# Layer 1's gate scan on eight cores: row parts kept in SBUF instead of DRAM, third sequence's loads asked for in the next stage

**Profiler page.** How to read it: one execution, slowest core, us unless ns; L and a number is a source line. 1 busy time by engine, 2 the same in 40 slices (tenths; PEclk the granted TensorE clock), 3 DMA queues, 4 the chain that set the end, 5 groups by cost and what they waited for, 6 DMA issues and landing times. The chain is left out here.

```text
span 1678.3 us, 26702 instructions; the slowest of 8 cores (1659.0 to 1678.3 us)
## 1 busy us (share of the span) xinstructions
PE 1441.4 (86%) x9608; PEld 953.6 (57%) x9608; DVE 1258.9 (75%) x2289; ACT 935.0 (56%) x1482; POOL 498.7 (30%) x634
## 2 busy tenths in 40 slices
PE   8899988899999969959997569997886799765698
PEld 5777777355443324428884348885434587444455
DVE  4888788699799979967767548887897866575643
ACT  4556566577477768877743434443863343266231
POOL 4656574000000000004563028886373001004000
PEclk7777799899999989979999879998997899998799
DMA  6431221334335545578876869882600000000000
GB/s 191 141 125 52 62 64 51 126 139 163 131 120 176 178 169 179 179 232 276 288 259 219 274 151 202 201 202 60 238 1 26 14 14 2 0 1 25 1 1 26
DMA packets 105987, 208.15 MB, mean 124 GB/s; under 512 B 13184, under 2 KB 50944, under 8 KB 104832
## 3 DMA queue, kind: packets, MB, share of 16 engines
q1 hardware_dynamic: 105856, 206.44, 40.3%
HBM read 132.94 MB, written 73.40 MB: 123 GB/s over the span
## 5 line engine op out<-in xcount | busy, mean ns | idle before, releaser
L1104 PE MATMUL q4b_ps_u<-X,wuT_high 128*128 128x512 f16 x384 | 115.8, 384 | 6.1 <-PEq L72 2.4
L1104 PE MATMUL q4a_ps_g<-X,wgT_high 128*128 128x512 f16 x384 | 114.2, 379 | 1.2 <-ACT X L1202 1.2
L1104 PE MATMUL q4c_ps_u<-X,wuT_high 128*128 128x512 f16 x384 | 114.2, 379 | 0.8 <-PEq L72 0.8
L1667 PE MATMUL q4d_ps_d<-wdT_high,uq 128*128 128x256 f16 x384 | 66.7, 279 | 17.1 <-DVE uq L1612 17.1
L2208 ACT ACTIVATE mlstm_E<-mlstm_ps_a 128x512 f32<-128x512 f32 x96 | 57.2, 596 | 32.5 <-PE mlstm_ps_a L2147 18.3
L319 PE MATMUL att_ps_o<-uq 128*128 128x256 f16 x384 | 56.3, 306 | 20.5 <-issue 20.5
L1104 PE MATMUL q4b_ps_u<-X,wuT_low 128*128 128x512 f16 x192 | 73.4, 382 | 0.0
L1104 PE MATMUL q4a_ps_g<-X,wgT_low 128*128 128x512 f16 x192 | 72.8, 379 | 0.0
L1104 PE MATMUL q4c_ps_u<-X,wuT_low 128*128 128x512 f16 x192 | 72.8, 379 | 0.0
L517 POOL TENSOR_TENSOR uq<-uq 128x512 f16<-128x512 f32 x32 | 40.6, 1270 | 98.5 <-PE att_ps_v L319 89.0
L1104 PEld LDWEIGHTS q4b_ps_u<-X,wuT_high 128*128 128x128 f16 x384 | 35.1, 98 | 60.7 <-DVE umax L1353 19.8
(11 more groups left out here) (712 smaller groups left out, 4553.2 us busy)
## 6 DMA issues: line engine op xcount, KB each, us to landing
memory_keys<-ctx_parts SPq DMA_DIRECT2D x64, 256.0 KB, 4.2
units<-q4a_gate SPq DMA_DIRECT2D x24, 512.0 KB, 2.6
q4b_gate<-units SPq DMA_DIRECT2D x24, 512.0 KB, 4.4
units<-q4b_gate SPq DMA_DIRECT2D x24, 512.0 KB, 5.0
q4c_prod<-units SPq DMA_DIRECT2D x24, 512.0 KB, 4.5
units<-q4c_prod SPq DMA_DIRECT2D x24, 512.0 KB, 5.3
q4d_o<-units SPq DMA_DIRECT2D x24, 512.0 KB, 7.6
values<-q4d_vp SPq DMA_DIRECT2D x32, 260.0 KB, 4.7
```

Source lines behind the costliest of these rows:

```text
L1104: mm = nc.tensor.matmul(out[:, b * TB:(b + 1) * TB], weights[:, h * H0 + j * P:h * H0 + (j + 1) * P], xp[:, (part * DH + h) * TB:(part * D ...
L1667: mm = nc.tensor.matmul(ps_d[c % BANKS][:, j * D:(j + 1) * D], part_of(c * HQ4 + h // 2, o)[:, h % 2 * TB + j * P:h % 2 * TB + (j + 1) * P ...
```

**Timings so far.**

| what | value |
|---|---|
| time, median of three runs | 1675.06 us |
| span of the profiled execution (slowest core, core 4) | 1678.3 us |
| spans of the 8 cores in it | 1659.0 to 1678.3 us |
| PE busy / DVE busy / ACT busy | 86% / 75% / 56% of the span |
| scan's four gate loads asked for | 957.27 to 959.24 us |
| keys of one sequence, two loads | 256 KB each, 4.5 us to landing (median, 940 to 1010 us) |
| queries of one sequence, two loads | 128 KB each, 4.7 us |
| values of one sequence | 260 KB, 4.5 us |
| stores of the parts of a and of m | 192 KB each, 9.4 and 10.1 us |
| loads of a sequence's rows, `AT` and `MV` | 6 KB each |
| last exponent matmul of the mLSTM stage begins | 1150.6 us |

**Task.**

```python
log_fg = jax.nn.log_sigmoid(fg)
cs = jnp.cumsum(log_fg, axis=2)
cs_shift = jnp.concatenate([jnp.zeros_like(cs[:, :, :1]), cs[:, :, :-1]], axis=2)
logfg_mat = cs - jnp.swapaxes(cs_shift, -2, -1)
logfg_mat = jnp.where(ltr, logfg_mat, -jnp.inf)
log_D = logfg_mat + jnp.swapaxes(ig, -2, -1)
max_log_D = jnp.max(log_D, axis=-1, keepdims=True)
D = jnp.exp(log_D - max_log_D)
qk = jnp.einsum('bhsd,bhtd->bhst', qh, kh / math.sqrt(DH))
C = qk * D
sum_C_abs = jnp.abs(jnp.sum(C, axis=-1, keepdims=True))
normaliser = jnp.maximum(sum_C_abs, jnp.exp(-max_log_D))
C_norm = C / (normaliser + EPS)
h = jnp.einsum('bhst,bhtd->bhsd', C_norm, vh)
```

**Modification.** The parts of a and m get buffers that outlive the stage, and no DRAM copy is made. A sequence's rows of `AT` are copied from the 4 partitions of its heads by one DMA, and its rows of `MV` by three, one for each part; so a sequence's rows take four requests instead of two. Before the stage ends, the loads of two sequences are asked for instead of three; those of the third are asked for in the mLSTM stage, behind the rows of sequences 1 and 2.

```diff
@@ -1689,10 +1689,10 @@
         R = self.R
         self.gi, self.gf, self.li, self.lf, self.f, self.e, self.cs, self.a, self.m, self.ra, self.rm, self.ones = (
             ph.sb(f"scan_{n}", [R, S]) for n in ("gi", "gf", "li", "lf", "f", "e", "cs", "a", "m", "ra", "rm", "ones"))
-        self.ap, self.mp = (ph.sb(f"scan_{n}", [R, 3 * S], BF16) for n in ("a_parts", "m_parts"))
+        self.ap, self.mp = k.ap, k.mp
         self.Bi, self.Bf, self.warm = (ph.sb(f"scan_{n}", [R, 1]) for n in ("bi", "bf", "warm"))
-        self.f_loaded, self.i_loaded, self.step, self.acts, self.turned, self.stored, self.a_part, self.a_rest, self.m_part, self.m_rest = (
-            ph.sem(f"scan_{n}") for n in ("f_loaded", "i_loaded", "dve_step", "act_step", "turned", "stored", "a_part", "a_rest", "m_part",
+        self.f_loaded, self.i_loaded, self.step, self.acts, self.turned, self.a_part, self.a_rest, self.m_part, self.m_rest = (
+            ph.sem(f"scan_{n}") for n in ("f_loaded", "i_loaded", "dve_step", "act_step", "turned", "a_part", "a_rest", "m_part",
                                           "m_rest"))
 
     def third(self, t, i):
@@ -1708,13 +1708,6 @@
 
         for at, dst, sem in ((1, self.gf, self.f_loaded), (3, self.lf, self.f_loaded), (0, self.gi, self.i_loaded), (2, self.li, self.i_loaded)):
             sp.dma_start(dst[:, :], self.k.gD[:, at * NH1:(at + 1) * NH1, :]).then_inc(sem, 16)
-
-    def store(self, sp):
-
-        sp.wait_ge(self.a_part, 3)
-        sp.dma_start(self.k.aD, self.ap[:, :]).then_inc(self.stored, 16)
-        sp.wait_ge(self.m_part, 3)
-        sp.dma_start(self.k.mD, self.mp[:, :]).then_inc(self.stored, 16)
 
     def part(self, act, out, i, src, ready, value, sem, scale):
 
@@ -1869,9 +1862,10 @@
     def arguments(self, sp, n):
 
         k, i, rows = self.k, n % RING1, slice(n * NH1, (n + 1) * NH1)
-        sp.dma_start(k.AT[i][0:3 * NH1, :], k.aD[rows, :].rearrange("h (r s) -> (h r) s", r=3)).then_inc(self.am_loaded[i], 16)
-        sp.dma_start(k.MV[i][3 * NH1:3 * NH1 + 3, :].rearrange("r (h s) -> r h s", h=NH1),
-                     k.mD[rows, :].rearrange("h (r s) -> r h s", r=3)).then_inc(self.am_loaded[i], 16)
+        sp.dma_start(k.AT[i][0:3 * NH1, :], k.ap[rows, :].rearrange("h (r s) -> h r s", r=3)).then_inc(self.am_loaded[i], 16)
+        for r in range(3):
+            sp.dma_start(k.MV[i][3 * NH1 + r:3 * NH1 + r + 1, :].rearrange("o (h s) -> o h s", h=NH1),
+                         k.mp[rows, r * S:(r + 1) * S]).then_inc(self.am_loaded[i], 16)
 
     def keys(self, sp, n, half):
 
@@ -1946,13 +1940,13 @@
                 for i in range(RING):
                     sp.wait_ge(stored[i], 32 * (k.NB // RING))
                 scan.load(sp)
-                for n in range(RING1):
+                for n in range(RING1 - 1):
                     for half in range(2):
                         memory.keys(sp, n, half)
                         memory.queries(sp, n, half)
                     memory.values(sp, n)
-                scan.store(sp)
-                sp.wait_ge(scan.stored, 32)
+                sp.wait_ge(scan.a_part, 3)
+                sp.wait_ge(scan.m_part, 3)
                 sp.wait_ge(rows_step, ROWS)
                 memory.arguments(sp, 0)
 
@@ -2117,7 +2111,7 @@
                 for n in range(1, NB):
                     wait(sp, a_done, (n - RING1 + 1) * U)
                     memory.arguments(sp, n)
-                    if n < RING1:
+                    if n < RING1 - 1:
                         continue
                     wait(sp, qk_done, (n - RING1 + 1) * U)
                     for half in range(2):
@@ -2131,7 +2125,7 @@
                 def arguments(n, u):
                     i, at = n % RING1, n * U + u
                     if u == 0:
-                        pe.wait_ge(am_loaded[i], 32 * (n // RING1 + 1))
+                        pe.wait_ge(am_loaded[i], 64 * (n // RING1 + 1))
                     wait(pe, e_ready, at - 1)
                     ps = ps_a[at % 2]
                     heads = k.MV[i][:, :].rearrange("p (a o s) -> p o a s", a=2, o=2)
@@ -3933,13 +3927,13 @@
     R = k.NB * NH1
     k.xpD = nc.dram_tensor("x_parts", (k.NB, P, 2 * DH * S), F16, kind="Internal").ap()
     k.gD = nc.dram_tensor("gate_sums", (k.NB, 4 * NH1, S), F32, kind="Internal").ap()
-    k.aD, k.mD = (nc.dram_tensor(n, (R, 3 * S), BF16, kind="Internal").ap() for n in ("gate_a", "gate_m"))
     with ExitStack() as ctx:
         sb = lambda n, s, d=F32: ctx.enter_context(nc.sbuf_tensor(n, s, d))
         k.floorT = sb("floorT", [P, SC * R])
         k.AT = [sb(f"AT{i}", [P, S], BF16) for i in range(RING1)]
         k.MV = [sb(f"MV{i}", [P, NH1 * S], BF16) for i in range(RING1)]
         k.later, k.bigI = sb("later1", [P, P], BF16), sb("bigI1", [P, P], BF16)
+        k.ap, k.mp = (sb(f"gate_{n}", [R, 3 * S], BF16) for n in ("a_parts", "m_parts"))
         memory, ints = MemoryLoads(k, sb), WeightIntegers(k, sb, q8)
         phase_gate_projections(k, a["L1_gw"], a["L1_bi"], a["L1_bf"], memory, ints)
         phase_mlstm(k, 1, a["L1_ow"], memory, ints)
```

**After the run.** Run time went up by 1.0%.

The changed kernel takes 1691.60 and 1693.05 us where the kernel before takes 1673.02 and 1675.06 us: ratio 1.0101, 95% interval 1.0064 to 1.0139, about 17 us slower by that ratio and 18.3 us by the means of these four runs. (Runs in which one die ran at a lower clock, 1791 to 1820 us for these two kernels, are left out of every comparison here.) The profiled execution has a span of 1689.9 us, on core 6.

The account below looks back on a forecast made before the run. The prediction took a chain of DMAs, not an engine, to bound the kernel where the change acts. Its sum was 1675 - 7 + 0 to 1, so 1668 us, with 1664 to 1673 us as the range.

Parts of the forecast that it names:

- TensorE waits 8.2 us at the start of the stage: Start of the mLSTM stage: TensorE idles 8.20 us because the stores wait behind three sequences' loads, about 3.1 MB.
- 7 us of it would be saved: Start of the mLSTM stage: TensorE should begin at about 975.2 instead of 982.2 us, 7 us earlier.
- TensorE's idle matmuls and the meeting of the engines: Stage boundary after the change: these end last, idle matmuls until 974.02 us and about 1.1 us for the engines to meet.
- the stores and their round trip: Stage boundary: the change takes these away, so sequence 0's rows land by about 974 us.
- The third sequence's loads inside the stage: mLSTM stage: 1.03 MB (5 us) moves inside it, but is needed only about 10 us after the start.
- Each later sequence costs two requests more, some 0.3 us each: SyncE in the mLSTM stage: two further requests per sequence, some 0.3 us each, giving at most 1 us back.
- has that room: SyncE in the mLSTM stage: it waits 46.3 us over 29 sequences for TensorE, 1.6 us each, so further requests fit.
- strongest case for a slower kernel: mLSTM stage: 0.6 us times 31 does not fit SyncE's waits; 19 us lost against 7 won, 1687 us; slower by over 2%: 0.01.

**Why the prediction was wrong.**

The main cause of the outcome: after the change, SyncE's time for making requests bounds the mLSTM stage. The change gave it four requests for a sequence's rows in place of two, and they take 2.55 us instead of 0.67. A round of requests became 5.94 us long where the stage had gone at 5.33 us a sequence. The stage, from its first to its last score matmul, grew from 170.3 to 193.8 us in the mean of the cores, against 5.4 us won at its beginning, and the kernel takes about 17 us more. TensorE's waits for queries grew from 0.7 to 22.3 us. With the three requests for `MV` given to ScalarE and the copies left as they are, the stage went back to 174.8 us and the time to 1.0009 of before.

Point by point:

- The forecast said that TensorE waits 8.2 us at the start of the stage because the stores of the row parts stand behind three sequences' loads, and that 7 us of it would be saved. That was right. The boundary, from the scan's first load to the first score matmuls, shrank from 23.8 to 18.4 us in the mean of the cores; on the slowest cores the stretch from the first request for keys to the stage's first matmul shrank from 22.3 to 15.5 us. What ends it now is what was named, TensorE's idle matmuls and the meeting of the engines. The gain was put down first to the stores and their round trip, though, and all of it can be had without touching them: with the third sequence's loads moved alone, and the parts still going through DRAM, the boundary was 18.5 us. With the round trip removed and those loads left in place it was 21.1 us. The round trip was costly because of what stood ahead of it.
- The third sequence's loads inside the stage were said to be affordable. Alone they are: the stage was 171.5 us with them, 1.2 us more than before. Beside the four requests a sequence they cost 4.7 us.
- The step that failed: "Each later sequence costs two requests more, some 0.3 us each", and SyncE "has that room". The 0.3 us is the length of the single requests for rows in the kernel before, 0.27 to 0.39 us on the profiled core. The three new ones take 0.62 us each with the gaps between them, as long as the requests for keys and queries (0.58 to 0.62 us in the profile before), and the `AT` request rose to 0.70 us. The room was 1.6 us a sequence, as said, but it was measured while SyncE still paused in each round: once it no longer pauses, the request for values also takes 0.59 us instead of 0.35. The added 2.12 us do not fit into 1.6.
- The forecast's strongest case for a slower kernel was this mechanism, two more requests that do not fit into SyncE's waits, at 0.6 us a sequence, 19 us in all, 1687 us; slower by over 2% had a chance of 0.01, and a time above 1673 us was left outside the range. The mechanism is the one that came; its size, 23.5 us in the stage, was met nearly by luck. The 0.6 us stood for two requests of 0.3 us, none of which fitted; in fact 2.12 us were added, 1.6 of which fitted, and the round grew by 5.94 - 5.33 = 0.61 us.

**What to carry to other kernels.**

A queue that asks for loads is an engine with a busy time, though the profile does not count it as busy: add up its requests for one turn of the loop from the timeline, and compare the sum with the turn. Price a new request by the row of a request with its own shape that also follows another at once. Where there is none, price it by the longest loads of that queue, and not by the small ones: here a transfer of 2 KB took as long to ask for as one of 256 KB, about 0.6 us, and the 6 KB of `AT` from SBUF took longer, 0.70 us. Before a round trip through DRAM is removed, see what stands in front of it: moving later the loads that nobody needs yet shortened the start of the stage by 5.3 us here, as much as the whole change, and the stage itself grew by only 1.2 us.

**What the runs showed of the hardware.**

- The length of a request does not follow its bytes. One request for three `MV` rows (6 KB, from DRAM) took 0.27 us on cores 0, 2, 4 and 6 and 0.33 us on cores 1, 3, 5 and 7 (medians). A request for one row in four pieces (2 KB) took 0.60 us from DRAM and 0.58 us from SBUF, and 0.58 us on ScalarE's queue as on SyncE's. One for 256 KB of keys took 0.57 to 0.66 us on the profiled cores of the two kernels. Why one row costs about twice what three rows do was not tried.
- The request for `AT` took 0.70 us from SBUF on every core, and from DRAM 0.39 us on cores with even numbers and 0.44 to 0.45 us on the others. Its pattern changed with its source.
- The same request is shorter after a pause: that for values took 0.35 us behind a wait and 0.59 us behind another request.
- Small copies within SBUF did not slow keys and queries that shared SyncE's queue (3.9 and 4.3 us to landing on one core, before 4.2 and 4.6). With 0.14 MB of the copies on ScalarE's queue, queries landed after 5.6 to 7.8 us on all eight cores; of the kernel before one core of eight had such a crowded queue, 6.1 us, and seven had 4.4 to 4.9 us. Whether the second queue causes it was not isolated.
